# Attention's side work dealt to the eight units in another order

### What does this kernel compute?

```python
x = x + L0_gnn(layernorm(x), adj, ...)      # three graph convolutions
x = x + L0_ffn(layernorm(x), ...)           # 8 experts, top 2
x = x + L1_gnn(layernorm(x), adj, ...)      # the attention stage
x = x + L1_ffn(layernorm(x), ...)           # 64 experts, top 2, and a shared expert

def L1_gnn(X, A, Wp, bp, C):                # 8 heads of 32
    Xp = einsum('bnd,hdk->bhnk', X, Wp) + bp
    Xc = einsum('bhnk,hjk->bhnj', Xp, C)
    attn = tanh(A[:, None] * einsum('bhnj,bhmj->bhnm', Xc, Xp))
    return relu(heads_joined(einsum('bhnm,bhmk->bhnk', attn, Xp)))

def L1_ffn(x, gate_w, ...):
    scores = sigmoid(x @ gate_w.T)
    top_scores, top_idx = top_k(scores, 2)  # weights: scores over their sum, x 2.5
    pos = place of each pair within its expert (running count), at most 512 kept
    buf[expert, pos] = x                    # the scatter
    ...
    return shared_expert(x) + routed
```

### What does the change do?

The same instructions are issued on every engine in another order. On VectorE the choice of each token's own places moves from unit 2 to unit 0, the statistics of norm 3 from unit 1 to the end of unit 2, those of norm 1 from unit 4 to unit 3, and the choice of rows from unit 3 to unit 4. On ScalarE the application of norm 3 moves from unit 2 to the end of unit 3. On GpSimd the scale and shift of norm 1 stand ahead of both scatters and no longer between them. Semaphores and their counts stay as they are.

```diff
@@ gpsimd, graph
                 if not is_at(b, 0):
                     scale3(b - 1)
-                if b > 1:
-                    scatter(q - 1, h, b - 2, 0)
                 if more:
                     scale1(b + 2)
                 if b > 1:
+                    scatter(q - 1, h, b - 2, 0)
                     scatter(q - 1, h, b - 2, 1)
@@ scalar, side
                         if not last:
                             evac_turned(xt, 0, COUNT, tr_done, xt_ready, b + 1)
                             evac_turned(xt, 1, LEFT, tr_done, xt_ready, b + 1)
-                        if post:
-                            apply3(q - 1 + h, 1 - h, b - 1)
                     if u == 3:
                         if not last:
                             evac_projection(b + 1, 1 - h, 0, COUNT)
+                        if post:
+                            apply3(q - 1 + h, 1 - h, b - 1)
@@ vector, side
                         if late:
                             places_of(b - 2)
+                            own_places_of(b - 2)
                         if not post:
                             stats1(1)
                     if u == 1:
                         split_c(b, 1, LEFT)
                         if post:
                             add_attention(b - 1, 1, COUNT)
-                            stats3(b - 1)
                         if going_down:
                             add_shared(b - 2, 0, RIGHT)
                     if u == 2:
-                        if late:
-                            own_places_of(b - 2)
                         if going_down:
                             add_shared(b - 2, 1, RIGHT)
-                    if u == 3 and late:
-                        rows_of(b - 2, h)
+                        if post:
+                            stats3(b - 1)
+                    if u == 3 and more:
+                        stats1(b + 2)
                     if u == 4:
                         if not last:
                             split_projection(b + 1, 1 - h, 0)
-                        if more:
-                            stats1(b + 2)
+                        if late:
+                            rows_of(b - 2, h)
```

### What does the profiler show before the change?

The page is one execution under the profiler, slowest core; times in us unless marked ns, Lnnn a source line. Parts: engine busy times, 40 slices in busy tenths (PEclk is TensorE's granted clock), DMA queues, the critical chain, the costliest instruction groups (busy, mean ns, idle before and its releaser), DMA issues. The chain is left out here.

```text
span 2073.8 us, 38074 instructions
## 1 busy us (share of the span) xinstructions
PE 1880.1 (91%) x12096; PEld 1416.6 (68%) x12096; DVE 1484.0 (72%) x3276; ACT 1230.7 (59%) x1870; POOL 1046.7 (50%) x1246
## 2 busy tenths in 40 slices
PE   7999999992999999999489999998988799998995
PEld 6999888982888888888234454444434378888863
DVE  5777787763566666666379989999888566666658
ACT  4444444430666666657388888887877267766730
POOL 3355665553233333333556567567653447777730
PEclk9999999995999999999799999999999899999998
DMA  8445544313455555545432422322321076555668
GB/s 309 154 176 184 184 152 145 123 42 132 155 175 173 175 178 180 178 175 171 144 102 82 141 78 66 124 75 94 115 82 40 8 242 213 172 165 156 174 231 345
DMA packets 136793, 311.58 MB, mean 150 GB/s; under 512 B 36030, under 2 KB 66848, under 8 KB 132576
## 3 DMA queue, kind: packets, MB, share of 16 engines
q1 hardware_dynamic: 106144, 267.71, 38.1%
q0 software_dynamic: 30528, 42.37, 5.9%
HBM read 202.61 MB, written 147.56 MB: 169 GB/s over the span
## 5 line engine op out<-in xcount | busy, mean ns | idle before, releaser
L1928 DVE TENSOR_TENSOR c_att<-c_p_s,adj 128x1024 f32<-128x1024 f32 x256 | 300.4, 1215 | 56.0 <-PE c_p_s L1431 56.0
L1723 ACT ACTIVATE c_att<-c_att 128x1024 f32<-128x1024 f32 x256 | 268.5, 1056 | 118.0 <-DVE c_att L1928 111.3
L1017 POOL DMA_INDIRECT moe_y<-b_y,b_goal x144 | 157.1, 1091 | 326.4 <-DVE b_y L1069 292.9
L2296 POOL DMA_INDIRECT moe_y<-adj,d_goal x236 | 236.1, 1001 | 107.6 <-issue 62.2
L176 PE MATMUL b_p_y<-b_w2h,b_hh 128*128 128x256 f32 x576 | 169.3, 294 | 7.8 <-DVE b_hl L182 4.4
L498 POOL DMA_INDIRECT moe_in<-a_xn,a_rows x128 | 141.5, 1105 | 57.6 <-issue 29.2
L182 DVE TENSOR_TENSOR b_hl<-b_ht,b_hh 128x512 fp32r<-128x512 f32 (+1 forms) x160 | 101.5, 639 | 88.7 <-ACT b_ht L1175 88.7
L177 PE MATMUL b_p_y<-b_w2l,b_hh 128*128 128x256 f32 x576 | 160.8, 279 | 0.0
L178 PE MATMUL b_p_y<-b_w2h,b_hl 128*128 128x256 f32 x576 | 160.6, 279 | 0.0
L1387 POOL DMA_INDIRECT moe_in<-c_xn,c_rows x128 | 131.2, 1025 | 53.1 <-issue 38.1
L1444 PE MATMUL c_p_o<-c_att,c_xp 128*32 128x512 f32 x1024 | 139.7, 618 | 6.4 <-ACT c_att L1723 4.1
(11 more groups left out here) (282 smaller groups left out, 5636.5 us busy)
## 6 DMA issues: line engine op xcount, KB each, us to landing
b_w<-in_moe_w SPq DMA_DIRECT2D x80, 512.0 KB, 4.4
moe_in<-b_zeros SPq DMA_DIRECT2D x65, 520.0 KB, 11.2
adj<-in_adj SPq DMA_DIRECT2D x32, 1024.0 KB, 5.5
d_xin<-moe_in SPq DMA_DIRECT2D x38, 520.0 KB
b_xin<-moe_in SPq DMA_DIRECT2D x32, 520.0 KB, 6.2
c_g<-moe_y SPq DMA_DIRECT2D x32, 512.0 KB, 6.1
moe_y<-c_zeros SPq DMA_DIRECT2D x32, 512.0 KB
d_w<-in_moe_w SPq DMA_DIRECT2D x64, 256.0 KB
```

The source lines that it names most:

```text
L1017: pool.indirect_dma_start(out=m["moe0_y"], out_offset=bass.IndirectOffsetOnAxis(ap=goal[:, h, t:t + 1], axis=0), in_=y[:, h, t, :], in_off ...
L1723: act.activation(part, part, ACT.Tanh).then_inc(att_ready, 1)
L1928: dve.tensor_tensor(att[:, u % 2, 2 * c:2 * c + 2, :], p_s[:, 2 * c:2 * c + 2, :], adj[:, h, u % T, :].unsqueeze(1).broadcast_to([P, 2, N] ...
L2296: pool.indirect_dma_start(out=m["moe1_y"], out_offset=bass.IndirectOffsetOnAxis(ap=goal[0:n, j, t:t + 1], axis=0), in_=y[0:n, j, t, :], in ...
```

### How fast was the old version?

| | |
|---|---|
| time, median of 3 runs | 2076.17 us (2074.35 to 2080.83) |
| profiled execution, its own time | 2075.64 us |
| its span | 2073.8 us |
| TensorE matmul busy | 1880.1 us, 91% |
| VectorE busy | 1484.0 us, 72% |
| ScalarE busy | 1230.7 us, 59% |
| GpSimd busy | 1046.7 us, 50% |
| products (L1928), 256 | 300.4 us busy, 1215 ns each |
| tanh (L1723), 256 | 268.5 us busy, 1056 ns each |

### What did the forecast say?

TensorE, without slack, was taken to bound graphs 2 to 9, VectorE units 0 to 2 of the later six. Eight graphs at about 1.8 us make +14 us, the later near zero; forecast 2087 us, range 2066 to 2103.

### Did it help?

The edit cost 1.1% of the run time.

The changed kernel takes 2101.37 us (median of 7 runs, 2095.63 to 2104.48) against 2077.09 us for the kernel before in the same comparison (8 runs): a ratio of 1.0114, 95% interval 1.0099 to 1.0128, 24 us slower. The profiled execution's span went from 2073.8 to 2102.0 us; the one after took 2103.88 us, 2.5 us above its kernel's median, so the spans lie further apart (28.2 us) than the medians (24.3 us).

A forecast was written before the change was run, and what follows sets the result against it.

The forecast's parts named there:

- The terms named: Attention stage: eight graphs at about 1.8 us make +14 us; the later six graphs come out near zero.
- this chain: Graphs 2 to 9: norm 3 statistics wait behind the second shared addition, ScalarE scales c_xn late, TensorE stalls 1.5 to 2 us.
- One reading in it: Unit 2, kernel before: the place choice filled VectorE's wait for the down product, which ends at 1261.7.
- The term that was too small: Graphs 2 to 9, with shared up and down products: about 1.8 us more per graph, +14 us over eight.
- the later graphs near zero: Later six graphs: VectorE gains about 1.4 us each in units 0 to 2, ScalarE's queue takes about 1.5 us back.
- GpSimd has room: GpSimd's scatters start a unit later, but its waits have room for that; no size given.
- The strongest counter-case: TensorE's busy figure hides waits, transposes find the tile ready, 14 graphs gain 1 us each: 2062 us; chance of faster 0.23.

### Why was the prediction wrong in size and right in direction?

The forecast was 2087 us, 11 us slower; the kernel became 24 us slower (2101.37 against 2077.09 us, ratio 1.0114), just inside the range of 2066 to 2103 us. The terms named (14 us in the eight graphs with the down product, nothing in the others) make 2090 us from 2076; no term accounts for the 3 us between that and 2087.

**The main cause.** 17.8 of the stage's 24.9 us lie in graphs 2 to 9, where the shared expert's down product runs and TensorE had no slack. There the statistics of norm 3 were put at the end of unit 2, behind an addition that waits for the down product. VectorE stood idle for 1.31 us before this addition; products, tanh and the application of norm 3 came late one after the other; TensorE waited 1.18 us for the applied tile. With only the statistics put ahead of the addition the kernel took 2090.74 us: 10.7 of the 24.3 us went away, and so did both waits. With the statistics at the end of unit 2 and their application at the end of unit 3 as the only moves, the kernel took 2095.11 us, 18 us above the kernel before. There the place choice still filled unit 2, VectorE did not wait, and TensorE's 1.18 us came all the same. So what costs is that the statistics end late in unit 2, be it behind a wait or behind more work.

The prediction named this chain. It put TensorE's transposes of the applied tile 1.9 us later in the graph than before; by the traces they came 1.93 us later (mean of the eight graphs). It spoke of a stall of 1.5 to 2 us; measured were 1.18 us for the tile and 0.38 us for the tanh behind it. One reading in it was wrong. It said that before, the place choice filled a wait for the down product. There was none to fill: the down product ended at 1261.71 us, and VectorE was at its products until 1261.86 us (unit 2 of that graph in the kernel before):

```profile
1259.51 2.35 DVE L1928 TENSOR_TENSOR c_att<-c_p_s,adj 128x1024 f32<-128x1024 f32 x2
```

The wait opened because unit 1 became shorter and VectorE reached unit 2 sooner than TensorE could finish the down product: this ended 2.2 us after the unit's products had begun in the kernel before, and 3.6 us after them in the changed kernel.

**The term that was too small.** For each of these eight graphs the prediction took 1.8 us; it was 2.22 us. It had counted the place choice in unit 0 only as a small delay. But unit 0 grew by 0.91 us, and the split that follows the products of unit 1 came late, so that TensorE waited another 0.48 us for c_xctl. With the place choice put back in unit 2, unit 0 fell from 5.18 to 4.51 us in these graphs, that wait was gone, and the graph took 39.91 us instead of 40.50. Unit 1 was to end about 1.1 us earlier; it ended 0.57 us earlier (0.91 us lost in unit 0, 1.48 won in unit 1). Unit 1 did not get below 4.68 us: there the products, the split of c_xctl, TensorE's transposes and the next scores follow one another.

**The step that failed: the later graphs near zero.** The prediction gave VectorE a gain of 1.4 us in units 0 to 2 of the six later graphs, which the queue on ScalarE would take back. Those units took 12.8 us before and 13.2 us after in graphs 10 to 13: the same floor of 4.68 us in unit 1, unit 0 longer by 0.76 us and unit 2 by 0.48 us. The queue on ScalarE did cost, with unit 5 longer by 1.14 us. Graphs 10 to 13 became 1.06 us longer each, 4.2 us together. The moved statistics and application alone, in the old kernel, made these graphs 1.26 us longer.

**The step that failed: GpSimd has room.** It had none once the statistics of norm 1 were asked for in unit 3. In graph 0 VectorE stood 5.38 us before them, waiting for GpSimd's additions, and the graph became 4.0 us longer; with these statistics back in unit 4 it took 34.02 us again (34.54 before). In graph 10 the same wait was 1.63 us, since the scatters began 22 to 24 us into a graph instead of 16 to 18, and the second four waited up to 6.1 us for the first four to land. In the eight graphs before that GpSimd's later round had room, as forecast: VectorE never waited there for GpSimd's additions. Nor is the later round the main cost of the whole: the statistics and the application of norm 3 moved alone, with GpSimd's order and rows as before, made 18 of the 24.3 us.

**The strongest counter-case** said that TensorE's busy share of 49.56 in 50 us hid waits, and that its transposes would find the tile ready. In the eight graphs before the change TensorE stood idle for 0.66 us of 38.28, and after it for 2.53 us of 40.50; the transposes waited 1.18 us.

**What stays open.** The costs do not add up. The statistics and the application of norm 3, moved alone in the old kernel, cost 18 us; moved back in the new one they saved 11.6 us in graphs 2 to 9 and lost as much in graphs 10 to 13 and 0 (11.0 and 1.4 us), and the kernel took 2103.61 us. In the later graphs ScalarE then waited 10.2 us for GpSimd's factors between 1390 and 1540 us (1.9 us before that edit). No kernel has only the statistics moved and not their application, so their shares of the 18 us are not told apart. So nothing here says that any other single move is worth a fixed number of microseconds.

### What carries over to other kernels?

A piece of side work that waits for nothing, and that another engine needs, belongs in front of one that waits for another engine; moving it behind makes everything later in that engine's order inherit the wait (here 10.7 us over the kernel). Evening out units by their busy sums is not enough: write down for each unit the round trip that sets its least length (here 4.68 us for unit 1), and what must be ready from the slowest helper engine at the new place. Undo moves in the changed kernel as well as doing them alone in the old one, since one delay can hide another.

### What did the runs show of the hardware?

VectorE's multiplication of two SBUF operands (128x256) took a median of 419 ns in the kernel before and 872 ns, up to 998 ns, in the kernel where it ran beside GpSimd's additions of two SBUF operands; GpSimd's eight additions took 5.93 us there, and 5.55 us in the kernel before. The Trainium skill says in "SBUF — State Buffer", section "Who interferes with whom", that a VectorE instruction with two SBUF inputs contends with a GpSimd instruction that reads SBUF. The traces agree, and the tensor-reduce of the same place choice, with one input, kept its 686 ns in every kernel. A place in the order is thus also a place beside another engine's work. When these additions moved into the same unit as the multiplication, the kernel took 2112.96 us, although it had fewer of the change's moves than the changed kernel.

In the same kernel one wait of 1.67 us on TensorE, otherwise nearly always busy, was followed by a stretch of 4 us with a granted clock of 0.59, in which eight transposes took 1.76 us instead of 1.09. In three other graphs of that kernel a wait of 1.64 to 1.67 us at the same place was followed by a granted clock of 1.00.
